# First-layer blocks in four column tiles, and work moved from VectorE to ScalarE and GpSimd, in a fused DLRM tower

## What was changed

Each block of a round is no longer one 128x128 matmul but four of 128x32, in the column tiles that the sums use. Rounds 1, 2 and 3 are copied to SBUF by ScalarE like round 0; GpSimd adds rounds 1 and 2 to round 0 (`merge`, eight adds placed in the plan), and rounds 4 and 5 are added by VectorE to round 3. At the end VectorE writes the sum of the two parts to PSUM, where ScalarE copied one part. From group 34 on GpSimd multiplies the copied tile, as `multiply_copied` already has it; VectorE did so for all 50.

```diff
-POOL_ROUNDS = []
-POOL_FROM = 50
+SECOND = 3
+POOL_ROUNDS = [1, 2]
+POOL_FROM = 34
 PLAN = """ ...
-    cross 8 1, cross 8 2, ahead 3 3 3, cross 8 3, cross 8 4, ahead 4 0 4, cross 8 5, cross 8 6, ahead 4 1 4
-    turn 9, cross 8 7, view 4 0, cross 9 0, ahead 4 2 4, view 4 1, cross 9 1, view 4 2, cross 9 2, ahead 4 3 4
+    cross 8 1, cross 8 2, merge 1 0, ahead 3 3 3, cross 8 3, merge 1 1, cross 8 4, merge 1 2, ahead 4 0 4
+    cross 8 5, merge 1 3, cross 8 6, merge 2 0, ahead 4 1 4, turn 9, cross 8 7, merge 2 1, view 4 0, cross 9 0
+    merge 2 2, ahead 4 2 4, view 4 1, cross 9 1, merge 2 3, view 4 2, cross 9 2, ahead 4 3 4, view 4 3, cross 9 3
...
-COPIED_ROUNDS = [0] + POOL_ROUNDS
+COPIED_ROUNDS = [0] + POOL_ROUNDS + [SECOND]
 # scalar, after its plan
-            for n in range(NB1):
-                if ADDED_ROUNDS:
-                    act.wait_ge(ahead_added, block_number(ADDED_ROUNDS[-1], n) + 1)
-                else:
-                    act.wait_ge(merged, block_number(POOL_ROUNDS[-1], n) - NB1 + 1)
-                act.wait_ge(h1_opened, n + 1)
-                nc.scalar.copy(h1_ps[n], h1_part[:, 0, n, :]).then_inc(h1_laid, 1)
 # vector, add_ahead
-                nc.vector.tensor_tensor(h1_part[:, 0, n, :], y_ps[:, bank("ahead", r, n), :], h1_part[:, 0, n, :],
+                nc.vector.tensor_tensor(h1_part[:, SECOND, n, :], y_ps[:, bank("ahead", r, n), :], h1_part[:, SECOND, n, :],
                                         ALU.add).then_inc(ahead_added, 1)
 # vector, after its plan
+            for n in range(NB1):
+                if POOL_ROUNDS:
+                    dve.wait_ge(merged, block_number(POOL_ROUNDS[-1], n) - NB1 + 1)
+                dve.wait_ge(ahead_copied, block_number(SECOND, n) + 1)
+                if ADDED_ROUNDS:
+                    dve.wait_ge(ahead_added, block_number(ADDED_ROUNDS[-1], n) + 1)
+                dve.wait_ge(h1_opened, n + 1)
+                nc.vector.tensor_tensor(h1_ps[n], h1_part[:, 0, n, :], h1_part[:, SECOND, n, :],
+                                        ALU.add).then_inc(h1_laid, 1)
 # tensor, hidden1_ahead
-                mm = nc.tensor.matmul(y_ps[:, bank("ahead", r, n), :], w1_sb[:, zc, P * n:P * n + P], z_sb[:, zc, :],
-                                      start=(zc == ROUNDS[r][0]), stop=(zc == ROUNDS[r][-1]))
+                for q in range(CH):
+                    at = P * n + DIM * q
+                    mm = nc.tensor.matmul(y_ps[DIM * q:DIM * q + DIM, bank("ahead", r, n), :], w1_sb[:, zc, at:at + DIM],
+                                          z_sb[:, zc, :], start=(zc == ROUNDS[r][0]), stop=(zc == ROUNDS[r][-1]))
```

More of the change, by code:

```diff
@@ L128 @@
     cross 7 4, ahead 3 0 3, view 3 5, cross 7 5, inner 3 0, ahead 3 1 3, turn 8, inner 3 1, cross 8 0, ahead 3 2 3
-    cross 8 1, cross 8 2, ahead 3 3 3, cross 8 3, cross 8 4, ahead 4 0 4, cross 8 5, cross 8 6, ahead 4 1 4
-    turn 9, cross 8 7, view 4 0, cross 9 0, ahead 4 2 4, view 4 1, cross 9 1, view 4 2, cross 9 2, ahead 4 3 4
-    view 4 3, cross 9 3, view 4 4, cross 9 4, ahead 5 0 5, view 4 5, cross 9 5, inner 4 0, ahead 5 1 5, inner 4 1
-    ahead 5 2 5, cross 9 6, ahead 5 3 5, cross 9 7
+    cross 8 1, cross 8 2, merge 1 0, ahead 3 3 3, cross 8 3, merge 1 1, cross 8 4, merge 1 2, ahead 4 0 4
+    cross 8 5, merge 1 3, cross 8 6, merge 2 0, ahead 4 1 4, turn 9, cross 8 7, merge 2 1, view 4 0, cross 9 0
+    merge 2 2, ahead 4 2 4, view 4 1, cross 9 1, merge 2 3, view 4 2, cross 9 2, ahead 4 3 4, view 4 3, cross 9 3
+    view 4 4, cross 9 4, ahead 5 0 5, view 4 5, cross 9 5, inner 4 0, ahead 5 1 5, inner 4 1, ahead 5 2 5
+    cross 9 6, ahead 5 3 5, cross 9 7
 """
```

## The program it belongs to

```python
iidx, jidx = jnp.triu_indices(40, k=1)
z = jnp.einsum('bpd,pde,bpe->bp', e[:, iidx, :], bilinear_matrices, e[:, jidx, :])   # (512, 780)
h = jnp.concatenate([z, dense_ctx], axis=1)                                          # (512, 796)
h = jnp.maximum(h @ W_top1 + b_top1, 0.0)                                            # (512, 512)
h = jnp.maximum(h @ W_top2 + b_top2, 0.0)                                            # (512, 256)
y = h @ W_top3                                                                       # (512, 1)
```

## The kernel as it stood

| | before |
|---|---|
| median of 3 runs (lowest to highest) | 188.63 us (188.6 to 189.96) |
| the profiled execution: time, span | 188.51 us, 186.7 us |
| TensorE (PE) busy | 173.4 us, 93% |
| VectorE (DVE) busy | 161.1 us, 86% |
| ScalarE (ACT) busy | 79.8 us, 43% |
| GpSimd (POOL) busy | 96.2 us, 52%, nothing after slice 28 of 40 |
| L730 `bilinear` matmuls | 57.0 us, x400 |
| L742 `sum_group` matmuls | 53.1 us, x400 |
| L760 `hidden1_ahead` matmuls | 27.0 us, x48 |
| L623, L627 products on VectorE | 91.0 us, x107, and 33.9 us, x50 |
| L640 adds of the rounds on VectorE | 13.6 us, x20, mean 682 ns |
| chain of waits, by engine | DVE 46%, PE 40%, DMA 5%, ACT 3% |

### One profiled run, no edit

One profiled execution on the slowest core, in us unless ns is written; L12 is line 12 of the kernel. 1 busy time (PEld: TensorE's weight loads), 2 busy tenths in 40 slices (PEclk: granted clock), 3 DMA queues, 4 the chain that ended last, 5 costly groups with the idle time before them and its releaser, 6 DMA issues.

```text
span 186.7 us, 3359 instructions
## 1 busy us (share of the span) xinstructions
PE 173.4 (93%) x1336; PEld 50.3 (27%) x1337; DVE 161.1 (86%) x226; ACT 79.8 (43%) x121; POOL 96.2 (52%) x102
## 2 busy tenths in 40 slices
PE   7696999899999999999989999899998999997994
PEld 2242444222222222222212222222121222221462
DVE  1786999699999999999999999999999999994200
ACT  4449799326743591223133462213214553116211
POOL 4788777777777777877777787772000000000000
PEclk9889999999999999999999999999999999999999
DMA  5999999110000000110000100110000000000000
GB/s 152 350 395 406 409 405 383 39 17 14 13 14 16 14 14 11 14 18 11 14 14 14 14 14 11 18 14 9 0 4 0 0 0 4 0 0 0 0 4 0
DMA packets 8376, 13.19 MB, mean 71 GB/s; under 512 B 2573, under 2 KB 6033, under 8 KB 7977
## 3 DMA queue, kind: packets, MB, share of 16 engines
q1 hardware_dynamic: 5136, 11.29, 15.9%
q0 software_dynamic: 3072, 1.58, 5.2%
q10 hardware_dynamic: 152, 0.11, 0.2%
HBM read 12.97 MB, written 0.00 MB: 69 GB/s over the span
## 4 chain that ended last, share of the span: by engine, by line
DVE 46%; PE 40%; DMA 5%; ACT 3%; issue 3%; SPq 1%; ACTq 0%
DVE prod L623 29%; PE y_ps L730 11%; DVE prod L627 10%; PE y_ps L688 9%; PE z_ps L742 8%; PE y_ps L760 5%; DMA scratch<-in_small 5%; DVE scratch L640 5%; PE y_ps L783 2%; PE y_ps L819 2%; PE y_ps L815 2%; DVE emb_t L609 2%; PE z_ps L688 1%; ACT scratch L493 1%; ACT y_ps L573 1%
## 5 line engine op out<-in xcount | busy, mean ns | idle before, releaser
L460 POOL DMA_INDIRECT gathered<-in_table,rows_sb x96 | 95.0, 990 | 29.2 <-issue 29.0
L623 DVE TENSOR_TENSOR prod<-y_ps,emb_t 128x1024 f32<-128x1024 f32 (+1 forms) x107 | 91.0, 893 | 2.7 <-PE y_ps L730 2.6
L730 PE MATMUL y_ps<-emb_t,m_sb 32*128 32x512 f32 x400 | 57.0, 639 | 4.7 <-DVE prod L623 3.7
L529 ACT COPY y_copy<-y_ps 128x512 f32<-128x512 f32 x50 | 29.3, 587 | 73.7 <-PE y_ps L730 73.6
L742 PE MATMUL z_ps<-prod,sel_z_sb 128*32 128x512 f32 x400 | 53.1, 604 | 0.0
L627 DVE TENSOR_TENSOR prod<-y_copy,emb_t 128x512 f32<-128x512 f32 x50 | 33.9, 679 | 0.0
L688 PE MATMUL y_ps<-onehot,scratch 128*32 128x512 bf16 x374 | 25.0, 399 | 3.4 <-DVE onehot L603 3.4
L730 PEld LDWEIGHTS y_ps<-emb_t,m_sb 32*128 32x128 f32 x400 | 15.9, 183 | 44.9 <-issue 30.0
L603 DVE TENSOR_SCALAR onehot<-scratch,row_of_sb 128x2048 bf16<-128x2048 int16 (+1 forms) x36 | 24.2, 735 | 3.9 <-ACT scratch L493 2.1
L760 PE MATMUL y_ps<-z_sb,w_sb 128*128 128x512 f32 x48 | 27.0, 645 | 0.0
L519 ACT COPY emb_t<-emb_t 32x512 f32<-32x512 f32 (+1 forms) x30 | 18.5, 616 | 1.4 <-DVE emb_t L609 0.8
(11 more groups left out here) (40 smaller groups left out, 50.9 us busy)
## 6 DMA issues: line engine op xcount, KB each, us to landing
prod<-in_ids_rows SPq DMA_DIRECT2D x3, 1024.0 KB, 9.1
m_sb<-in_m_in SPq DMA_DIRECT2D x6, 512.0 KB, 9.1
w_sb<-in_w SPq DMA_DIRECT2D x1, 1792.0 KB
gathered<-in_table,rows_sb POOLq DMA_INDIRECT x96, 2.4
scratch<-in_small SPq DMA_DIRECT2D x2, 640.0 KB, 7.4
scratch<-in_small SPq DMA_DIRECT2D x2, 512.0 KB, 6.4
w_sb<-in_w SPq DMA_DIRECT2D x1, 512.0 KB
m_sb<-in_m_in SPq DMA_DIRECT2D x1, 128.0 KB, 10.7
```

What stands on the lines that cost most here:

```text
L460: pool.indirect_dma_start(out=gathered[:, g, u, :], out_offset=None, in_=table[:, :], in_offset=bass.IndirectOffsetOnAxis(ap=rows_sb[:, GA ...
L529: nc.scalar.copy(y_copy[:, m % COPY_SLOTS, :], y_ps[:, bank(m, COPIED), :]).then_inc(y_copied, 1)
L623: nc.vector.tensor_tensor(prod[:, m % PROD_SLOTS, t:t + n, :], y_ps[:, bank(m, t):bank(m, t) + n, :], emb, ALU.mult).then_inc(prod_ready, 1)
L730: mm = nc.tensor.matmul(y_ps[:, bank(m, t), :], m_sb[DIM * t:DIM * t + DIM, m, :], emb_t[DIM * t:DIM * t + DIM, x // CH, :], start=True, s ...
```

## On the chip

The kernel now needs 3.3% less time.

The changed kernel takes 183.43 us (median of 4 runs, 182.34 to 186.04) against 189.27 us for the kernel before (now four executions, 188.6 to 189.96): ratio 0.9669, 95% interval 0.9602 to 0.9736. Every ratio leaves out executions over 1.5% above the fastest of their kernel, so it is not the quotient of the two medians beside it, and the profiled execution of the changed kernel, the longest of its four at 186.04 us (span 184.2 us), is one of those left out.

The account below looks back on a forecast made before the run. Through the 50 groups TensorE and VectorE were taken as both full and nearly balanced, with TensorE the limit after the change. The terms summed as 188.6 - 4.1 - 3.0 - 0.6 + 2.7 = 183.6 us, between 181.0 and 187.5 us.

Parts of the forecast that it names:

- Blocks in the sums' tiling: First-layer blocks on TensorE, right behind a sum in its column tiles: about 0.17 us less each, 4.1 us for 24 blocks.
- Slack for the transposes, and the end: VectorE's slack mostly hides six 0.70 us transposes, about 3 us; last multiply and laying leave the final chain, about 0.6 us.
- What GpSimd gives back: GpSimd multiplies only after its last gather, about 127.5 us, delaying group 34's product; not made up, about 2.7 us lost.
- The slower way: GpSimd's 24 operations at 2.04 us each end at 176.5 us; kernel about 194.5 us; slower by over 1% given 0.09.

## Afterwards

### Why the prediction was right, and where it was not

The prediction gave 183.6 us, 181.0 to 187.5; 183.43 us was measured. It had four terms: 4.1 us from shorter blocks, 3.0 us from VectorE's slack hiding its six transposes, 0.6 us at the end, and 2.7 us given back because GpSimd can multiply only behind its last gather.

That the sum came within 0.2 us of the median is in part luck: measured one by one, the first term came out smaller, and the last one has no single size.

**The main cause.** Before, VectorE was the limit and TensorE almost one too: a pair of groups with a block took VectorE 5.26 to 5.28 us, and TensorE's sets of matmuls for it, one behind the other, 5.19 us (from the sum at 120.87 to the sum at 126.06 us). With one transpose of 0.70 us, eight groups with their four blocks took VectorE about 21.7 us, which is the measured 21.4 to 21.8 us; TensorE's sets alone would be 20.8 us. The change lowers both, and that is why it pays. In the kernel before VectorE's adds, one for each such unit of work, are 5.28 and 5.26 us apart; in the changed kernel 5.00 and 4.99 us (timelines, before and changed):

```profile
120.87 1.06 PE L742 MATMUL z_ps<-prod,sel_z_sb 128*32 128x512 f32 x8
...
145.30 0.68 DVE L640 TENSOR_TENSOR scratch<-y_ps,scratch 128x512 f32<-128x512 f32 x1
...
150.58 0.68 DVE L640 TENSOR_TENSOR scratch<-y_ps,scratch 128x512 f32<-128x512 f32 x1
...
155.84 0.68 DVE L640 TENSOR_TENSOR scratch<-y_ps,scratch 128x512 f32<-128x512 f32 x1
```

```profile
143.88 0.69 DVE L631 TENSOR_TENSOR scratch<-y_ps,scratch 128x512 f32<-128x512 f32 x1
...
148.88 0.69 DVE L631 TENSOR_TENSOR scratch<-y_ps,scratch 128x512 f32<-128x512 f32 x1
...
153.87 0.69 DVE L631 TENSOR_TENSOR scratch<-y_ps,scratch 128x512 f32<-128x512 f32 x1
```

The experiments separate the two, each against the kernel before. With the tiles alone the kernel won 0.7% (interval 0.3 to 1.0%), 1.2 us in the trace: VectorE still needed its time, and eight groups still took 21.4 to 21.7 us, but for the first stretch, whose blocks VectorE does not add (20.55 us instead of 21.31 us). With the moved work alone and no wait for GpSimd it was 1.9% faster (interval 1.1 to 2.8%), 3.6 us in the trace: eight groups took 20.7 to 21.0 us, TensorE's own pace. With both and no wait it was 3.8% faster (interval 3.1 to 4.6%), 7.1 us in the trace, so on top of the moved work the tiles were worth 3.5 us. The changed kernel keeps a gain of 3.3%.

**Blocks in the sums' tiling: right.** A block behind a sum costs 0.88 us to its start and 0.97 us to the next group's, against 0.99 and 1.06 us before: 0.20 us less, where 0.17 us was said. Over the 24 blocks 3.5 us were measured on top of the moved work, where 4.1 us was said, and not 24 times 0.20, or 4.8 us: with the shorter blocks TensorE's short waits from chunk 0 to the end of the groups, mostly for VectorE's products, come to 1.9 us, with whole blocks to 0.6 us. The condition, that VectorE must be lowered too, was in the prediction's first paragraph but not in its sum; the tiles' term only stands beside the next one. The Trainium skill says in "TensorEngine Tiling (Array Packing)", section "Key Properties", that a change of tiling mode drains TensorE; the starts of the sets here fit that, 0.88 us apart without a change and 0.97 to 1.07 us with one, so that a change costs about 0.1 to 0.2 us.

**Slack for the transposes, and the end: right in size.** 3.6 us was said, 3.0 us for transposes that VectorE's slack hides and 0.6 us for the last multiply and the laying, which leave the chain to the last chunk of z. The moved work alone, without a wait, gave 3.63 us. About 0.5 us of it lies in the end, where the stretch between the last two chunks went from 19.98 to 19.45 us. The laying did that: the last chunk is copied 1.13 us after its last sum starts, before 1.59 us, while that sum starts no sooner behind the one before it, so the last multiply gave nothing.

**What GpSimd gives back: right in mechanism, not in all that follows.** The prediction had GpSimd's product of group 34 two to three us late behind the last gather, and 2.7 us given back. TensorE does wait for it, 3.95 us in the profiled execution, and a multiply costs 1.28 us where 1.3 us was estimated. GpSimd then alternates a multiply and a merge every 2.45 us, about a group's pace, so the wait is not made up. What the prediction had not seen is that TensorE's clock falls after the wait: in the profiled execution the next three sets of matmuls took 5.53 us instead of 2.92 us, and from chunk 0 to the end it took 6.0 us more than the kernel without the wait (141.48 against 135.44 us). That execution is the longest, 186.04 us. Taking the wait away, by starting the multiplies and all merges four groups later, made the kernel 2.2 us faster by medians (181.21 against 183.43 us), and 1.2 us against the median of the three other executions (182.36 us), where 2.7 us was said; the intervals of the two ratios overlap. Two of those executions, at 182.34 and 182.36 us, show mean clocks of 1.0 and 0.99, against 0.97 in the profiled one, so they cannot have lost the clock for as long; how long they waited was not recorded.

**What it never weighed: the operands that VectorE and GpSimd share.** The start at group 34 has a second side. With GpSimd's multiplies moved to group 38 alone, GpSimd ran four merges at once, and one VectorE multiply with both operands in SBUF took 5.78 us instead of 0.68 us; with none on GpSimd, eight merges made it 10.63 us and the kernel took 192.2 us, slower than before. Both times the multiply outlasts the row of merges by 0.83 us (5.78 less 4.95, 10.63 less 9.80), little more than the 0.68 us it takes alone. In the changed kernel VectorE has no such multiply left once GpSimd starts computing, and its 34 kept a mean of 680 ns. With the first merge behind VectorE's last such multiply it took 0.68 us again. The Trainium skill names this in the "GPSIMD Engine Reference", section "Specifications": GpSimd shares its SBUF interfaces with VectorE and contends with VectorE instructions that have two SBUF inputs. These runs agree, and show that the contention is not a slowdown but a standstill for as long as GpSimd's instructions follow each other. That the second SBUF operand is the reason rests on the contrast with VectorE's multiplies from PSUM, which kept their time; no run moved an operand to test it.

**The slower way** that the prediction named, 2.04 us for each operation of GpSimd and 194.5 us in all, did not come about: they take 1.28 us each.

What stays open: how much of the 183.43 us median is lost clock, since only one execution was profiled in full; and what GpSimd's multiplies are worth by themselves, since the run without them was spoiled by the merges.

### What to carry to other kernels

Where two engines are full at almost the same pace, a saving on the one that is slightly ahead shows as almost nothing (1.2 us here) until the other is lowered too (3.5 us then); compare the period of one unit of work on each engine, rare work such as the transposes included, and lower the longer one first. Before giving an engine work, look at what stands before it in its queue: here the gathers set the earliest start, and the right place for the first handed-over piece is the one that needs it just after. And hand work to GpSimd where VectorE no longer reads two operands from SBUF: here one such multiply waited out a whole row of GpSimd's additions. Whether additions spread out between VectorE's multiplies would do was not tried.

### What the runs showed of the hardware

- A VectorE multiply of two SBUF operands (128x512, float32) takes 0.68 us alone, and waits out whole rows of GpSimd additions: 5.78 us beside four of them (4.95 us), 10.63 us beside eight (9.80 us). VectorE multiplies with one operand in PSUM kept their 1.82 us for a group's three tiles while GpSimd multiplied and added in turn.
- A 128x512 float32 multiply or addition took GpSimd 1.28 us, and 1.22 to 1.27 us from start to start in a row, 1.9 times VectorE's 0.68 us.
- Four column tiles of 128x32 behind four others start 0.88 us later; whenever the tiling changes, the next set starts 0.97 to 1.07 us later.
- After TensorE stood for 3.95, 4.32 and 9.17 us, the next two or three sets of matmuls took 1.94 to 2.09 us each instead of 1.04 to 1.14 us, as at 1.2 GHz instead of 2.4. After 2.48 us the first set still took 1.06 us and the two behind it 2.08 and 1.79 us. The granted clock was 0.56 to 0.83 as the mean of the 10 us from 130 us in these four executions.
